# Bias correction summed over half the partitions, the second weight chunk sent in two transfers, and one load for all adapter indices

## The diff under test

Five things change. The second weight chunk (k = 1) is sent as columns D:CB first and columns 0:D second, each with its own semaphore, and VectorE's cast of columns 0:D waits for the second alone. The eight adapter indices are loaded into registers by one call ahead of the eight adapter transfers, in place of a load ahead of each; the first pair of x stays directly behind the weight chunks, ahead of the adapters.

The bias row b_base no longer starts the sum: it gets its own transfer behind all of x, its own high and low part, and its own two rows of `g_st` (`GK` grows from 98 to 100). The sum's first term moves from VectorE to ScalarE, and its zero fill by GpSimd goes. VectorE then adds partitions 64 to 127 onto 0 to 63, and high and low part are stacked into one 128-partition tile, so that two matmuls with the matrix of ones take the place of four. GpSimd's first subtraction now waits for the low part of that sum, and ScalarE rounds the last two pairs of x in one instruction each.

```diff
...
 AHEAD = 4
+HP = P // 2
 CH = D + WC
...
 LROW, HROW, CROW = 2 * R, 4 * R, 6 * R
-GK = CROW + 2
+GK = CROW + 4
 AW = R + WA + R
...
         bsum = sb("bsum", [P, WC])
-        bsum_hl = sb("bsum_hl", [P, 2, WC], F32R)
+        bsum_st = sb("bsum_st", [P, WC], F32R)
+        cb_hl = sb("cb_hl", [HP + 1, 2, WC], F32R)
+        c_hl, bb_hl = cb_hl[0:1], cb_hl[HP:HP + 1]
...
         hw = sb("hw", [P, PAIRS, 2, P])
+        hw_flat = hw[:].rearrange("p a t c -> p (a t c)")
+        upper, bb = hw_flat[0:HP, 0:WC], hw_flat[HP:HP + 1, 0:WC]
         hw_hi = sb("hw_hi", [P, NB, P], F32R)
...
+        def x_rounded(p, n):
+            return 2 * p + n + 1 if p < 2 else 3 + p
         def rt_at(b):
...
         w_in = [sem(f"w_in{k}") for k in range(KB)]
+        w1_rest_in = sem("w1_rest_in")
         idx_in = sem("idx_in")
...
-        bsum_zero = sem("bsum_zero")
         const = sem("const")
...
         m_lo_done = sem("m_lo_done")
+        bsum_first = sem("bsum_first")
         bsum_done = sem("bsum_done")
+        upper_done = sem("upper_done")
+        halves_done = sem("halves_done")
         bsum_hi_done = sem("bsum_hi_done")
...
         g_lo_done = sem("g_lo_done")
+        bb_hi_done = sem("bb_hi_done")
+        bb_lo_done = sem("bb_lo_done")
         c_done = sem("c_done")
...
                 sp.dma_start(wt[:, 0, W0_PIECES[n]], w[:, 0, W0_PIECES[n]]).then_inc(w0_in[n], 16)
-            for k in range(1, KB):
+            sp.dma_start(wt[:, 1, D:CB], w[:, 1, D:CB]).then_inc(w_in[1], 16)
+            sp.dma_start(wt[:, 1, 0:D], w[:, 1, 0:D]).then_inc(w1_rest_in, 16)
+            for k in range(2, KB):
                 sp.dma_start(wt[:, k, :], w[:, k, :]).then_inc(w_in[k], 16)
-                if k == 1:
-                    sp.wait_ge(bsum_zero, 1)
-                    sp.dma_start(bsum[0:1, :], bbase).then_inc(bbase_in, 16)
             sp.dma_start(xt[:, 0], x[:, 0]).then_inc(x_in[0], 16)
...
             sp.wait_ge(idx_in, 16)
-            for b in range(NB):
-                slot = sp.value_load(idx_sb[0:1, b:b + 1], min_val=0, max_val=SLOTS - 1)
+            _, slots = nc.values_load_multi_w_load_instructions(
+                idx_sb[0:1, :], engines=[mybir.EngineType.SP], min_val=0, max_val=SLOTS - 1)
+            for b, slot in enumerate(slots):
                 sp.dma_start(ab[:, b].rearrange("p c k r -> p (c k r)"),
...
                 sp.dma_start(xt[:, p], x[:, p]).then_inc(x_in[p], 16)
+            sp.dma_start(bb, bbase).then_inc(bbase_in, 16)
+            def spread(row, src):
+                sp.dma_start(g_st[row:row + 1, :, :].bitcast(F32),
+                             src.bitcast(F32).to_broadcast([1, PAIRS, WC])).then_inc(cst_in, 16)
+            sp.wait_ge(bb_hi_done, 1)
+            spread(CROW, bb_hl[:, 0:1, :])
+            sp.wait_ge(bb_lo_done, 1)
+            spread(CROW + 1, bb_hl[:, 1:2, :])
...
                     for i in range(2):
-                        sp.dma_start(g_st[CROW + i:CROW + i + 1, :, :].bitcast(F32),
-                                     bsum_hl[0:1, i:i + 1, :].bitcast(F32).to_broadcast([1, PAIRS, WC])
-                                     ).then_inc(cst_in, 16)
+                        spread(CROW + 2 + i, c_hl[:, i:i + 1, :])
             for p in range(PAIRS):
...
         def _(pool):
-            nc.gpsimd.memset(bsum[:], 0.0).then_inc(bsum_zero, 1)
             nc.gpsimd.memset(ident[:], 0.0).then_inc(id_zero, 1)
...
             def x_split(p, n):
-                pool.wait_ge(x_hi_done, 2 * p + n + 1)
+                pool.wait_ge(x_hi_done, x_rounded(p, n))
                 k = slice(2 * n, 2 * n + 2)
...
-            pool.wait_ge(bs_lo_done, 1)
+            pool.wait_ge(bsum_lo_done, 1)
             pool.wait_ge(ab_hi_done, 2)
...
             hi(wt_hi[:, 0, D + QB:CH], wt[:, 0, D + QB:CH]).then_inc(wc_hi_done, 1)
+            act.wait_ge(w0_in[2], 16)
+            nc.scalar.activation(bsum[:], wt[:, 0, D:CH], ACT.Copy,
+                                 scale=wt[:, 0, CH:CH + 1]).then_inc(bsum_first, 1)
...
                 act.wait_ge(x_in[p], 16)
-                for k in range(0, KB, 2):
-                    hi(x_hi[:, p, k:k + 2, :], xt[:, p, k:k + 2, :]).then_inc(x_hi_done, 1)
+                step = 2 if p < 2 else KB
+                for k in range(0, KB, step):
+                    hi(x_hi[:, p, k:k + step, :], xt[:, p, k:k + step, :]).then_inc(x_hi_done, 1)
...
             hi(as_hl[:, :, :, 0, :], ab[:, :, 0]).then_inc(ab_hi_done, 1)
-            act.wait_ge(bsum_done, KB)
-            hi(bsum_hl[:, 0], bsum[:]).then_inc(bsum_hi_done, 1)
+            act.wait_ge(halves_done, 1)
+            hi(bsum_st[0:HP], bsum[0:HP]).then_inc(bsum_hi_done, 1)
             for i in range(KB):
...
                 hi(am[:, i, 0, R:R + WA], ps[:, 2 * i + 1, 0:WA]).then_inc(m_hi_done, 1)
+            act.wait_ge(bbase_in, 16)
+            hi(bb_hl[:, 0], bb).then_inc(bb_hi_done, 1)
             x_high(1)
...
             for s, c in enumerate(COLS):
-                hi(bsum_hl[0:1, 0, c], ps[0:1, C_BANK + s, 0:c.stop - c.start]).then_inc(c_hi_done, 1)
+                hi(c_hl[0:1, 0, c], ps[0:1, C_BANK + s, 0:c.stop - c.start]).then_inc(c_hi_done, 1)
             x_high(2)
...
             def bias_sum(k):
-                if k > 0:
-                    dve.wait_ge(bsum_done, k)
+                if k == 1:
+                    dve.wait_ge(bsum_first, 1)
+                else:
+                    dve.wait_ge(bsum_done, k - 1)
                 nc.vector.scalar_tensor_tensor(out=bsum[:], in0=wt[:, k, D:CH], scalar=wt[:, k, CH:CH + 1],
...
                 if k == 1:
-                    dve.wait_ge(w_in[1], 16)
+                    dve.wait_ge(w1_rest_in, 16)
                     nc.vector.tensor_copy(wt_hi[:, 1, 0:D], wt[:, 1, 0:D]).then_inc(w1_hi_done, 1)
...
                 lo(wt_lo[:, k, 0:D], wt[:, k, 0:D], wt_hi[:, k, 0:D]).then_inc(w_lo_done, 1)
-                if k == 1:
-                    dve.wait_ge(bbase_in, 16)
-                bias_sum(k - 1)
+                if k > 1:
+                    bias_sum(k - 1)
             bias_sum(KB - 1)
+            dve.wait_ge(bsum_done, KB - 1)
+            nc.vector.tensor_copy(upper, bsum[HP:P]).then_inc(upper_done, 1)
+            dve.wait_ge(upper_done, 1)
+            nc.vector.tensor_tensor(bsum[0:HP], bsum[0:HP], upper, ALU.add).then_inc(halves_done, 1)
             dve.wait_ge(ab_hi_done, 1)
...
                bs_hi[:].rearrange("p k b r -> p b k r")).then_inc(bs_lo_done, 1)
+            dve.wait_ge(bsum_hi_done, 1)
+            lo(bsum_st[HP:P], bsum[0:HP], bsum_st[0:HP]).then_inc(bsum_lo_done, 1)
             for i in range(KB):
-                if i == 2:
-                    dve.wait_ge(bsum_hi_done, 1)
-                    lo(bsum_hl[:, 1], bsum[:], bsum_hl[:, 0]).then_inc(bsum_lo_done, 1)
                 dve.wait_ge(m_hi_done, 2 * i + 1)
...
                 lo(am[:, i, 1, R:R + WA], ps[:, 2 * i + 1, 0:WA], am[:, i, 0, R:R + WA]).then_inc(m_lo_done, 1)
+            dve.wait_ge(bb_hi_done, 1)
+            lo(bb_hl[:, 1], bb, bb_hl[:, 0]).then_inc(bb_lo_done, 1)
             for s, c in enumerate(COLS):
...
                 dve.wait_ge(c_hi_done, s + 1)
-                lo(bsum_hl[0:1, 1, c], ps[0:1, C_BANK + s, 0:c.stop - c.start],
-                   bsum_hl[0:1, 0, c]).then_inc(c_lo_done, 1)
+                lo(c_hl[0:1, 1, c], ps[0:1, C_BANK + s, 0:c.stop - c.start],
+                   c_hl[0:1, 0, c]).then_inc(c_lo_done, 1)
             dve.wait_ge(bt_hi_done, 1)
...
             for s, c in enumerate(COLS):
-                for i in range(2):
-                    last = mm(ps[:, C_BANK + s, 0:c.stop - c.start], ones_r[:], bsum_hl[:, i, c],
-                              start=(i == 0), stop=(i == 1))
+                last = mm(ps[:, C_BANK + s, 0:c.stop - c.start], ones_r[:], bsum_st[:, c], start=True, stop=True)
             last.then_inc(c_done, 1)
...
                     if b % 2 == 0:
-                        pe.wait_ge(x_hi_done, b + 2)
+                        pe.wait_ge(x_hi_done, x_rounded(b // 2, 1))
                         pe.wait_ge(x_lo_done, b + 2)
...
                 if p == 0:
-                    pe.wait_ge(cst_in, 32)
+                    pe.wait_ge(cst_in, 64)
                 pe.wait_ge(ht_lo_done, p + 1)
...
                 for t in range(2):
```

## What the kernel has to compute

```python
def cond(x, idx, W, b, lora_As, lora_Bs):          # x (8, 128, 512)
    base = einsum('bti,oi->bto', x, W) + b
    h = einsum('bti,bir->btr', x, lora_As[idx])    # rank 16, 32 slots
    return base + einsum('btr,bro->bto', h, lora_Bs[idx]) * 2.0

def ffn(y, W_base, b_base, W_router, A, B):
    yf = y.reshape(1024, 512)
    base = yf @ W_base.T + b_base
    rw, sel = top_k(yf @ W_router.T, 2)
    w = einsum('tk,tke->te', softmax(rw), one_hot(sel, 8))
    h = einsum('td,erd->ter', yf, A)               # 8 experts, rank 16
    return (base + einsum('ter,te,eor->to', h, w, B) * 2.0).reshape(8, 128, 512)

out = x + ffn(cond(x, itok_B_0_23, W, b, lora_As, lora_Bs), b_base=..., ...)
```

## Baseline

| what | value |
|---|---|
| median time of 3 runs | 67.6 us (67.44 to 67.7) |
| time of the profiled execution | 67.57 us |
| its span in the trace | 65.8 us |
| PE busy | 61.9 us, 94% of the span |
| PE weight loads busy | 60.8 us |
| DVE busy | 35.9 us |
| ACT busy | 21.5 us |
| POOL busy | 17.0 us |
| granted TensorE clock | 9 (90% or more) in all 40 slices |
| chain that ended last | PE 83%, DMA 9%, ACT 1%, DVE 1% |

### Its profile

The page is one execution under the profiler, slowest core; times in us unless marked ns, Lnnn a source line. Parts: engine busy times, 40 slices in busy tenths (PEclk is TensorE's granted clock), DMA queues, the critical chain, the costliest instruction groups (busy, mean ns, idle before and its releaser), DMA issues.

```text
span 65.8 us, 1181 instructions
## 1 busy us (share of the span) xinstructions
PE 61.9 (94%) x424; PEld 60.8 (92%) x424; DVE 35.9 (55%) x103; ACT 21.5 (33%) x46; POOL 17.0 (26%) x30
## 2 busy tenths in 40 slices
PE   5999979999999999999999999999999999999930
PEld 5979879999999999998999999999999999999920
DVE  0056289998599667015935495002668363857320
ACT  0660358905989399127104100010201040020000
POOL 6810000000699982695390000010100000000000
PEclk9999999999999999999999999999999999999999
DMA  0899998219999004245559999700044000013532
GB/s 0 247 376 259 393 411 262 71 54 175 217 356 369 25 0 101 60 104 129 123 136 339 275 283 401 267 15 0 0 159 159 10 0 0 0 66 123 215 146 87
DMA packets 5865, 10.55 MB, mean 160 GB/s; under 512 B 731, under 2 KB 2523, under 8 KB 5860
## 3 DMA queue, kind: packets, MB, share of 16 engines
q1 hardware_dynamic: 5570, 10.15, 48.0%
q10 hardware_dynamic: 290, 0.33, 1.5%
HBM read 7.37 MB, written 2.10 MB: 144 GB/s over the span
## 4 chain that ended last, share of the span: by engine, by line
PE 83%; DMA 9%; SPq 1%; ACT 1%; DVE 1%; issue 1%
PE ps L661 26%; PE ps L673 19%; PE ps L567 17%; DMA wt<-w_chunks 9%; PE ps L721 9%; PE ps L628 5%; PE ps L696 2%; PE ps L701 2%; PE ps L684 1%; PE ps L707 1%; SPq L223 1%; ACT wt_hi L330 1%; PE ps L639 1%; DVE xn L520 1%
## 5 line engine op out<-in xcount | busy, mean ns | idle before, releaser
L661 PE MATMUL ps<-am,x_hi 128*128 128x384 f32 x64 | 16.6, 340 | 0.0
L673 PE MATMUL ps<-bm,x_hi 128*128 128x280 f32 x64 | 13.0, 297 | 0.0
L661 PEld LDWEIGHTS ps<-am,x_hi 128*128 128x128 f32 x64 | 11.4, 188 | 0.0
L661 PE MATMUL ps<-am,x_lo 128*128 128x384 f32 x32 | 10.8, 338 | 0.0
L297 POOL TENSOR_TENSOR x_lo<-xt,x_hi 128x512 fp32r<-128x512 f32 x8 | 10.8, 1367 | 0.0
L673 PEld LDWEIGHTS ps<-bm,x_hi 128*128 128x128 f32 x64 | 10.2, 188 | 0.0
L673 PE MATMUL ps<-bm,x_lo 128*128 128x280 f32 x32 | 9.3, 291 | 0.0
L567 PE MATMUL ps<-wt_hi 128*128 128x280 f32 (+1 forms) x32 | 7.4, 327 | 0.5 <-ACT wt_hi L330 0.3
L520 DVE TENSOR_TENSOR xn<-ps,xn 128x280 f32<-128x280 f32 (+1 forms) x16 | 6.1, 418 | 2.4 <-PE ps L721 2.3
L567 PE MATMUL ps<-wt_lo,wt_hi 128*128 128x280 f32 (+1 forms) x32 | 7.0, 316 | 0.0
L567 PE MATMUL ps<-wt_hi,wt_lo 128*128 128x280 f32 (+1 forms) x32 | 6.5, 310 | 0.0
(11 more groups left out here) (70 smaller groups left out, 98.5 us busy)
## 6 DMA issues: line engine op xcount, KB each, us to landing
xt<-x_t SPq DMA_DIRECT2D x4, 512.0 KB, 6.5
xn<-x_n SPq DMA_DIRECT2D x4, 512.0 KB, 6.0
out_n<-xn SPq DMA_DIRECT2D x7, 256.0 KB, 2.0
wt<-w_chunks SPq DMA_DIRECT2D x3, 582.0 KB, 6.6
g_st<-g_hl SPq DMA_DIRECT2D x12, 81.0 KB, 2.1
ab<-adapters SPq DMA_DIRECT2D x8, 64.0 KB, 2.7
wt<-w_chunks SPq DMA_DIRECT2D x2, 128.0 KB, 2.9
btt<-b_t SPq DMA_DIRECT2D x1, 256.0 KB, 5.0
```

The lines of the kernel that those rows point to most:

```text
L661: last = mm(a_bank(b)[:, 0:R + WA], v[:, p, i, tok], am[:, i, level, at:at + R + WA], start=(i == 0 and n == 0), stop=False, skip_group_ch ...
L673: mm(b_bank(b)[:, 0:QB], v[:, p, i, tok], bm[:, i, level, :], start=(i == 0 and n == 0), stop=False, skip_group_check=True)
```

## On the chip

The kernel now needs 0.62% less time.

| what | before | after |
|---|---|---|
| median of 22 runs each, us | 67.4 (66.8 to 67.74) | 66.98 (66.42 to 67.56) |
| ratio of after to before | | 0.9938, 95% interval 0.991 to 0.9965 |
| profiled execution, us | 67.57 | 67.23 |
| its span, us | 65.8 | 65.5 |
| PE busy, us | 61.9 | 61.4 |

The ratio is 0.42 us off 67.4 us, with an interval of 0.24 to 0.61 us; the means of the 22 runs, 67.32 and 66.98 us, are 0.34 us apart. TensorE has two matmuls fewer, VectorE 2.0 us more to do.

What follows compares the result with a forecast made beforehand. TensorE was taken to bound the span, almost without a gap from 8.62 us on. Terms: 0.28 (second chunk) + 0.30 (two matmuls) - 0.1 (VectorE) = 0.48 us saved, so 67.1 us, range 66.7 to 67.5.

Steps and rivals of the forecast that it cites:

- 0.28 us for an earlier start on the second weight chunk: TensorE's wait at chunk two: 0.43 us cast ends it instead of ScalarE's 0.76 us rounding; 0.33 less about 0.05 us.
- 0.30 us for two matmuls saved: Bias sum over partitions on TensorE: four matmuls of 0.60 us become two, saving 0.30 us.
- 0.1 us lost to VectorE: Before the adapter matmuls: VectorE's first two parts of M ready near 19.1 us, TensorE wants them near 19.0 us.
- The 0.05 us taken off for the second transfer: Second weight chunk: about 0.05 us deducted from the 0.33 us gain for sending a second transfer.
- The estimate of VectorE's own work: VectorE's bias sum: one accumulation less (0.9 us), a copy and an addition more, together about 1.3 us.
- its four subtractions on x: GpSimd starts about 1.2 us later; its first pair of x comes near 22.9 us, just ahead of TensorE's need.
- some 4 us earlier: Adapter transfers (8.44 us of issue): shorter index loads move the adapters up by some 4 us.
- none of this ends a wait of TensorE: Adapter transfers: their earlier arrival, by some 4 us, ends no wait of TensorE.
- The rival of 68.3 us: b_base lands near 22.5 us, ScalarE waits, constants late for first use near 30 us: 68.3 us; slower given 0.07.

## Review

### Why the forecast time was right, and which of its terms was not

The forecast was 67.1 us, 0.48 us under the 67.6 us of the first three runs, made of 0.28 us for an earlier start on the second weight chunk, 0.30 us for two matmuls saved, and 0.1 us lost to VectorE. Measured were 66.98 us against 67.4 us: 0.42 us less, ratio 0.9938 (0.991 to 0.9965); by the means it is 0.34 us. That the two sums lie so close is in part luck. Only the 0.30 us is confirmed, the other two terms are not, and about as much as they add up to came from something the runs do not name.

**The main cause shown is the two matmuls saved.** TensorE works almost without a gap, and the bias sum's matmuls stand between the adapter products and the first matmul with x with nothing to hide behind. The chain shows four, 0.60 us together, before and two, 0.29 us together, after. With the sum's two matmuls done five times over, the changed kernel rose from ratio 0.9938 to 1.0089 (1.0052 to 1.0126): 0.25 us for each added pair, give or take 0.08, and 0.2 us by the means. With two matmuls for four as the only change, the kernel took 67.26 us, ratio 0.9958 (0.9914 to 1.0002). The forecast 0.30 us was the right term and about the right size, rather less than more. The interval of the direct test just includes no gain (means 67.17 and 67.37 us), so it is the slope that carries the verdict, and it was measured by adding matmuls, not by taking them away.

**Part of the gain is not assigned.** The changed kernel with its two sum matmuls done twice has four again, as before, and still took 67.05 us, ratio 0.9968 (0.9931 to 1.0004), by the means 0.25 us less than the kernel before. So some 0.2 us may come from the other parts: b_base and the zero fill out of the way of the weight transfers, the sum's first term on ScalarE, the one index load, the two transfers. Of these only the two transfers were measured alone, and the interval just includes no gain at all.

**The step that failed is the 0.28 us for the second chunk.** It said: TensorE waits for ScalarE's 0.76 us rounding, which starts when the whole chunk is in, and with the columns sent first the 0.43 us cast is the end of the wait. The durations in it are right for the profiled execution, and in that of the changed kernel TensorE did not wait: it started on the chunk at 8.03 us instead of 8.62 us, earlier by more than forecast, partly because the chunk was also in 0.18 us earlier and the first chunk's last matmuls began 0.20 us earlier. But with the two transfers as the only change the kernel took 67.32 us, ratio 1.0008 (0.9977 to 1.0038), which leaves no room for 0.28 us (ratio 0.9958). The 0.05 us taken off for the second transfer was never measured by itself. The term took one execution for all: the chunk was in at 7.73 us in the one that was read, and a version of the kernel that sends it in one transfer had it in at 6.79 us, 0.94 us earlier. TensorE was then still busy with the first chunk, whose last group of matmuls began at 7.18 us instead of 6.95 us, went over to the second at 8.38 us and never waited. A wait of 0.33 us in front of a landing that moves by 0.7 us and more between executions is not a term of 0.33 us, and where the chunk is early, the start on it is set by the first chunk. Inside the changed kernel, one transfer in place of two gave 0.9967 (0.993 to 1.0004) against 0.9938 (0.991 to 0.9965); the intervals overlap, so a small worth of the two transfers there stays open. Open too is why not even part of the late executions' wait comes back with the two transfers alone (means 67.29 against 67.35 us); no trace shows that kernel with a late chunk.

**VectorE's wait, charged with 0.1 us, is of the same kind.** The forecast had VectorE's first two parts of M ready at 19.1 us and TensorE wanting them at 19.0 us. In the changed kernel's profiled execution they were ready at 19.17 us, and TensorE stood idle for 0.33 us. I took that for the place where the chunk's gain is given back. But with the sum's low part behind the first four parts of M and GpSimd's start as before, the time did not fall by the 0.45 us this would make it: ratio 0.9953 (0.9913 to 0.9992), mean 66.99 us against 66.98 us. TensorE went from its first matmul on the second chunk to its first adapter matmul in 10.67 us with that order, and in 10.67 to 10.69 us in the three other altered versions, which have the new order. None of the four profiled versions of the changed kernel shows the wait, and three of them kept its order. It came with transfers that landed late: the third weight chunk at 9.02 us against 8.28 to 8.70 us in those four, the adapters at 15.59 us against 13.70 to 14.53 us. VectorE's addition of the halves, which does not depend on the adapters, was late already (15.68 us against 14.95 to 15.36 us); the adapters then held ScalarE's rounding of the sum until 16.75 us. So this small charge was not a steady cost either. The estimate of VectorE's own work was right: copy and addition took 0.49 + 0.83 = 1.32 us, and with late transfers, as in the profile it was made from, the first two parts of M were ready at 19.17 us. With earlier ones and the same order they were ready at 18.35 to 18.51 us. It left out the low part of b_base, one row of 648 elements, which took VectorE 1.79 us from 21.61 us on, without holding TensorE. GpSimd began its four subtractions on x at 20.16 us instead of 18.80 us; as forecast, TensorE did not wait for them.

**The rest of the change seems to make the added work on VectorE affordable.** With the two matmuls for four as the only change, VectorE kept all four accumulations and made the sum's low part while GpSimd was subtracting: 1.68 us. In its profiled execution, with a late chunk, the last part of M came at 23.48 us and took back about 0.24 of the 0.30 us. In the changed kernel one accumulation is ScalarE's, the low part took 0.83 us and the last part of M was ready at 21.58 us. The place of the low part alone does not decide it: with the old order it took 1.69 us, the last part of M came at 22.44 us, and TensorE still did not wait. That the parts protect the gain is read from these traces; no run measured each by itself.

**The index loads moved the adapters by less than forecast.** The forecast had them some 4 us earlier. Their issue ended at 11.41 us instead of 14.0 us, 2.6 us earlier, but the last one landed 4.49 us after its issue began: ScalarE's cast of them started at 15.59 us instead of 15.50 us. In the other executions with the one load it started at 13.70 to 14.53 us. The one load also begins the issue later, at 7.45 us instead of 5.56 us. Why the last landing took 4.49 us in that execution is not shown. The forecast said that none of this ends a wait of TensorE. In the changed kernel's profile it does: the chain runs from the late adapters over ScalarE and VectorE to TensorE's wait of 0.33 us. What the one load is worth in time was not measured.

**The rival of 68.3 us, b_base landing late behind all of x, did not come about.** It was to land near 22.5 us if the one load was not quicker. In the changed kernel ScalarE rounded b_base at 19.99 us without a wait. In the version with the sum done five times it waited 0.67 us for it, until 20.32 us, and TensorE did not wait for the constants.

### What to carry to other kernels

Where TensorE has no gaps, count its instructions on the chain: two matmuls there were worth about their time in the trace (0.2 to 0.3 us), as long as the engine that now does that work still delivers before its own deadline. A wait for a transfer that one profile shows is a sample: look at the spread of the kernel's times, and at the landing in every trace at hand, before its length becomes a term of the sum. To measure a term below the scatter of the runs, multiply it (five times the matmuls, not twice) and read the slope. And take the main term back out of the finished change: what is left of the gain belongs to the other parts.

### What the runs showed of the hardware that was not expected

The landing of the same transfers, issued in the same order, moved by 0.7 us between executions (6.83 to 7.55 us for the second weight chunk in the changed kernel and its versions with the same weight transfers). The kernel before, in one comparison, had spans of 65.1 to 66.1 us.

VectorE's subtraction of 64x648 elements, both inputs in SBUF, took 0.83 us with GpSimd idle and 1.69 us with GpSimd subtracting at the same time. The first line is of the changed kernel. The next fence is of the same kernel with the old order on VectorE and GpSimd, GpSimd's four subtractions one by one, with VectorE's two subtractions of SBUF operands beside them. All are lines of the timeline.

```profile
17.41 0.83 DVE L434 TENSOR_TENSOR bsum_st<-bsum,bsum_st 64x648 fp32r<-64x648 f32 x1 [0.30 <-ACT bsum_st L351]
```

```profile
18.73 1.30 POOL L318 TENSOR_TENSOR x_lo<-xt,x_hi 128x512 fp32r<-128x512 f32 x1
19.02 1.69 DVE L434 TENSOR_TENSOR bsum_st<-bsum,bsum_st 64x648 fp32r<-64x648 f32 x1
19.97 1.91 POOL L318 TENSOR_TENSOR x_lo<-xt,x_hi 128x512 fp32r<-128x512 f32 x1
21.84 1.29 POOL L318 TENSOR_TENSOR x_lo<-xt,x_hi 128x512 fp32r<-128x512 f32 x1
22.48 1.34 DVE L434 TENSOR_TENSOR cb_hl<-hw,cb_hl 1x648 fp32r<-1x648 f32 x1
23.09 1.89 POOL L318 TENSOR_TENSOR x_lo<-xt,x_hi 128x512 fp32r<-128x512 f32 x1
```

Both sides pay. VectorE's subtraction took 0.86 us more, and for each such VectorE instruction one GpSimd subtraction, the one that begins while it runs, takes 1.9 us instead of 1.3 us. In the changed kernel there is one VectorE subtraction of this kind beside GpSimd's four (b_base's low part), and they take 5.65 us together; here there are two, and they take 6.25 us.

VectorE's subtractions with one input in PSUM did not stretch beside GpSimd's: those of 128x368 took 0.53 us there, 1.2 times the 0.44 us of 128x280, less than their widths would have it. The Trainium skill, page "SBUF — State Buffer", section "SBUF: two separate sides", says that a VectorE operation with two SBUF inputs and a GpSimd operation that reads SBUF take turns on a shared port pair, each holding it for a whole instruction. The trace agrees: VectorE's stretch of 0.86 us is less than one GpSimd subtraction (1.3 us), as if it waited for the one that was running, and GpSimd's stretch of 0.6 us is less than the 0.83 us that VectorE's subtraction takes alone.
